# A ring of weight buffers for routed expert tiles: four buffers in place of five, and loads issued in another order

### What does this kernel compute?

```python
def _ffn(x, w1, w2, w3):
    return jax.nn.silu(x @ w1.T) * (x @ w3.T) @ w2.T
shared = jnp.zeros_like(xf)
for i in range(sw1.shape[0]):
    shared = shared + _ffn(xf, sw1[i], sw2[i], sw3[i])
logits = xf @ router_w.T + expert_bias
rw, sel = jax.lax.top_k(logits, TOPK)
rw = jax.nn.softmax(rw.astype(jnp.float32), axis=-1).astype(x.dtype)
onehot = jax.nn.one_hot(sel, E, dtype=x.dtype)
combine = jnp.einsum('tk,tke->te', rw, onehot)
def body(acc, ew):
    e1, e3, e2, cw = ew
    acc = acc + cw[:, None] * _ffn(xf, e1, e2, e3)
    return (acc, None)
out, _ = jax.lax.scan(body, jnp.zeros_like(xf), (w1, w3, w2, combine.T))
out = out + shared
```

### Which lines change?

The ring has four buffers in place of five: the fifth, a slice of `packed["dft"]` with the semaphore of the `moe` load, is dropped. The load for tile i waits until the up-projection of tile i - 4 is done, where it waited for that of tile i - 5. The counts in `sync_tiles` change too: the first four loads of weights, then the rows of half 0, then the weights up to tile 9, the rows of half 1, the weights up to tile 23, the results of half 0, the rest of the weights, the results of half 1. Before, these places were 5, 13 and 25.

```diff
-        w_in = [loaded["ffn0"], loaded["l2"], (masks_loaded, 32), (bias_rows, 48 + 16 * NB), loaded["moe"]]
+        w_in = [loaded["ffn0"], loaded["l2"], (masks_loaded, 32), (bias_rows, 48 + 16 * NB)]
         wtile = [part(tmp2[:].rearrange("p t d -> p (t d)"), 0, 2 * HE), part(tmp2[:].rearrange("p t d -> p (t d)"), 2 * HE, 2 * HE),
-                 part(packed["dft"], 0, 2 * HE), part(packed["dft"], 2 * HE, 2 * HE), part(packed["dft"], 4 * HE, 2 * HE)]
-        AHEAD = len(wtile)
+                 part(packed["dft"], 0, 2 * HE), part(packed["dft"], 2 * HE, 2 * HE)]
...
-                    pe.wait_ge(*past(w_in[i % AHEAD], 16 * (i // AHEAD + 1)))
+                    pe.wait_ge(*past(w_in[i % 4], 16 * (i // 4 + 1)))
...
-                if i >= AHEAD:
-                    sp.wait_ge(*past(tile_up, i - AHEAD + 1))
-                sp.dma_start(wtile[i % AHEAD], A["moe"][:, bass.ds(at, 2 * HE)]).then_inc(w_in[i % AHEAD][0], 16)
+                if i >= 4:
+                    sp.wait_ge(*past(tile_up, i - 3))
+                sp.dma_start(wtile[i % 4], A["moe"][:, bass.ds(at, 2 * HE)]).then_inc(w_in[i % 4][0], 16)
...
-            sync_weights(sp, 0, AHEAD)
+            sync_weights(sp, 0, 4)
             sync_rows_in(sp, 0)
-            sync_weights(sp, AHEAD, 13)
+            sync_weights(sp, 4, 10)
             sync_rows_in(sp, 1)
-            sync_weights(sp, 13, 25)
+            sync_weights(sp, 10, 24)
             sync_back(sp, 0)
-            sync_weights(sp, 25, NT2)
+            sync_weights(sp, 24, NT2)
             sync_back(sp, 1)
```

More of the change, by code:

```diff
@@ L1995, in pe_tiles @@
                         pe.wait_ge(*past(tile_hid, i - 3))
-                    pe.wait_ge(*past(w_in[i % AHEAD], 16 * (i // AHEAD + 1)))
+                    pe.wait_ge(*past(w_in[i % 4], 16 * (i // 4 + 1)))
                     for c in range(4):
-                        ins = nc.tensor.matmul(bank[i % 4][:, c * P:(c + 1) * P], wtile[i % AHEAD][:, c * P:(c + 1) * P],
+                        ins = nc.tensor.matmul(bank[i % 4][:, c * P:(c + 1) * P], wtile[i % 4][:, c * P:(c + 1) * P],
                                                xsT[:, g % 2, (i - i0) * P:(i - i0 + 1) * P], start=True, stop=True)
```

### Where does the old version spend its time?

The page is one execution under the profiler, slowest core; times in us unless marked ns, Lnnn a source line. Parts: engine busy times, 40 slices in busy tenths (PEclk is TensorE's granted clock), DMA queues, the critical chain, the costliest instruction groups (busy, mean ns, idle before and its releaser), DMA issues.

```text
span 517.1 us, 9756 instructions
## 1 busy us (share of the span) xinstructions
PE 448.2 (87%) x3171; PEld 330.7 (64%) x3171; DVE 363.3 (70%) x1329; ACT 280.2 (54%) x891; POOL 214.3 (41%) x242
## 2 busy tenths in 40 slices
PE   3970489999888999998878998999899999699986
PEld 2320489889663467677745654677569997378855
DVE  4799988956568377685379585887673245889675
ACT  2698477641422566663334553666425567779543
POOL 4999996031114540000040155312447758423341
PEclk9665559999999999999997999999999999899999
DMA  7207000000419000000000141000346981100001
GB/s 253 96 1 308 12 1 3 2 1 1 162 40 419 18 2 1 1 2 2 1 0 12 38 114 35 1 2 1 99 129 196 298 271 55 41 0 2 1 0 43
DMA packets 20536, 34.45 MB, mean 67 GB/s; under 512 B 2627, under 2 KB 14083, under 8 KB 19942
## 3 DMA queue, kind: packets, MB, share of 16 engines
q1 hardware_dynamic: 19014, 30.80, 17.8%
q0 software_dynamic: 1472, 3.03, 1.6%
HBM read 29.00 MB, written 6.81 MB: 69 GB/s over the span
## 4 chain that ended last, share of the span: by engine, by line
PE 60%; DVE 14%; POOL 11%; DMA 5%; ACT 4%; issue 3%; SPq 1%; ACTq 0%; DVEq 0%; POOLq 0%
PE bank L270 3%; PE bank L1055 3%; PE bank L2385 3%; PE bank L792 3%; PE bank L1101 3%; PE bank L1082 3%; PE bank L2351 3%; PE bank L1998 2%; PE bank L706 2%; PE bank L1725 2%; DVE arenaB L440 2%; PE bank L1698 2%; PE bank L2375 2%; PE bank L263 2%; PE bank L874 1%
## 5 line engine op out<-in xcount | busy, mean ns | idle before, releaser
L270 PE MATMUL bank<-in_ctx 128*128 128x512 f32 (+2 forms) x130 | 43.5, 464 | 0.0
L219 POOL TENSOR_SCALAR rtmp<-mv 128x4 f32<-128x4 f32 x12 | 3.0, 253 | 95.6 <-DVE mv L198 77.0
L2096 POOL DMA_INDIRECT ys_scratch<-arenaB,home x30 | 28.9, 964 | 10.7 <-ACT arenaB L2055 7.1
L2430 ACT ACTIVATE arenaB<-bank,arenaB 128x77 f32<-128x77 f32 x88 | 27.2, 355 | 7.4 <-DVE arenaB L2471 7.4
L270 PEld LDWEIGHTS bank<-in_ctx 128*128 128x128 f32 x130 | 21.4, 198 | 14.8 <-issue 13.9
L2240 DVE TENSOR_TENSOR in_ffn<-in_dft,bank 128x256 f32<-128x256 f32 x30 | 12.4, 420 | 25.6 <-PE bank L2016 17.7
L1112 DVE TENSOR_REDUCE nmax<-bank 128x1 f32<-128x512 f32 x32 | 20.5, 685 | 13.2 <-PE bank L1055 13.2
L440 DVE MATCH_REPLACE8 arenaB<-arenaB 128x77 f32<-128x77 f32 x128 | 26.8, 223 | 0.0
L1165 ACT ACTIVATE arenaB<-bank,nmax 128x512 f32<-128x512 f32 x32 | 21.7, 683 | 4.3 <-DVE nmax L1112 2.6
L2343 POOL TENSOR_TENSOR arenaB<-arenaB 128x385 f32<-128x385 f32 x8 | 13.4, 1679 | 19.8 <-DVE arenaB L2333 19.8
L277 ACT COPY xnT<-bank 128x512 f32<-128x512 f32 x14 | 8.4, 597 | 24.4 <-PE bank L263 24.4
(11 more groups left out here) (511 smaller groups left out, 1375.7 us busy)
## 6 DMA issues: line engine op xcount, KB each, us to landing
in_dft<-in_moe_dram SPq DMA_DIRECT2D x18, 256.0 KB
arenaA<-in_moe_dram SPq DMA_DIRECT2D x1, 3840.0 KB
tmp<-in_moe_dram SPq DMA_DIRECT2D x12, 256.0 KB
in_dft<-in_dft_dram SPq DMA_DIRECT2D x1, 2048.0 KB, 7.7
in_dft<-in_head_dram SPq DMA_DIRECT2D x1, 2048.0 KB, 7.6
arenaA<-in_l_dram SPq DMA_DIRECT2D x1, 2048.0 KB
xs_scratch<-in_spare_dram SPq DMA_DIRECT2D x2, 975.0 KB
arenaB<-xs_scratch SPq DMA_DIRECT2D x6, 260.0 KB, 4.8
```

The source lines that it names most:

```text
L270: nc.tensor.matmul(bank[into][:, 0:width], ident, packed["ctx"][:, 0:width], start=True, stop=True)
L2096: nc.gpsimd.indirect_dma_start(out=A[f"ys_scratch{b}"], out_offset=bass.IndirectOffsetOnAxis(ap=home[:, b, j:j + 1], axis=0), in_=ys[b][:, ...
L2430: ins = nc.scalar.activation(p3[:, n % 3, h, :], bank3(n, i)[:, (h - h0) * NC:(h - h0 + 1) * NC], ACT.Exp, bias=mx3[:, n % 3, h:h + 1], ac ...
```

### How long did it take before?

| | |
|---|---|
| median of 3 runs | 517.34 us (517.12 to 518.91) |
| profiled execution | 518.91 us, span 517.1 us |
| TensorE matmul busy | 448.2 us, 87% of the span |
| VectorE / ScalarE / GpSimd busy | 363.3 / 280.2 / 214.3 us |
| hardware DMA queue | 30.80 MB, 17.8% of 16 engines over the span |
| 398 to 406 us | PE busy 8.00 of 8.00, DMA share 0.94, 278 GB/s |
| 406 to 414 us | PE busy 6.97 of 8.00, DMA share 0.87, 285 GB/s |
| 414 to 422 us | PE busy 8.00 of 8.00, DMA share 0.85, 254 GB/s |

### Did it help?

The kernel now needs 0.51% more time.

The changed kernel takes 522.70 us (median of 20 runs, 517.72 to 525.64) beside 520.38 us for the kernel before (median of 20, 516.69 to 522.32). The ratio is 1.0051, with a 95% interval of 1.0032 to 1.0070: slower by 0.5%, or 2.7 us (0.0051 x 520.38), with an interval of 1.7 to 3.6 us. The forecast was 521.0 us, in a range of 518.5 to 524.0, and 0.75 for slower by over 0.5%; the interval has values on both sides of that 0.5%. The kernel before had stood at 517.34 us in its first three runs, so the forecast rise of 3.7 us was larger than the measured one.

What follows compares the result with a forecast made beforehand. The prediction took TensorE's routed tiles, almost never waiting, and the last chain through half 0's results to bound the kernel. It summed 517.3 + 2.8 (net delay) + 0.9 (small stalls) = 521.0 us, range 518.5 to 524.0 us.

Steps and rivals of the forecast that it cites:

- The scatter sets when the rows go: SyncE, before half 1's row loads: stands until the last scatter, 3.3 us long, lands; rows go at about 398.0, not 399.33.
- Tile 10 would start 3.9 us late: Tile 10's up-projection: weights issued at 400.5 land 5.15 us later, so it begins at 405.8 in place of 401.94.
- Net 2.8 us at tile 13, with the old wait gone: Tile 13: its old 1.03 us wait for weights goes, leaving 2.8 us of tile 10's 3.9 us delay.
- 0.9 us more in small waits: Four-buffer ring near half 0's read-back, with tile 24's weights queued right behind it: an estimated 0.9 us in small stalls.
- The load of 4.85 us: Loads near half 0's read-back took 4.85 us, beside some 4.3 us between a buffer's release and its use.
- The delay would reach the end: Half 0's results wait for tile 14; the last chain runs through them and TensorE's tiles, so the delay reaches the end.
- The time for the other side: Scatters land early, tile 10's weights land just in time, tile 13's stall is gone, four buffers cost nothing: 516.5 us.
- The ring of four: Weight ring: a load has some 4.3 us between its buffer's release and its use; 0.9 us in small stalls estimated.

### Why was the prediction right, and where its sizes were off?

**The main cause: tile 10's weights stand in SyncE's queue behind a wait and behind the row loads.** The change moved the four loads of half 1's rows (975 KB) from ahead of tile 13's weights to ahead of tile 10's. SyncE issues in order, so it first stood for the last scatter of those rows, then issued the loads, then the weights. (Times of tiles and issues in this part count from the first up-projection of the routed tiles.) In the second of two traces of the changed kernel, in which TensorE's clock did not fall, SyncE stood 2.0 us for the scatter, the rows went at 9.83 us, their four issues and the step to the weights took 3.08 us, and the weights went out at 12.91. With the row loads on ScalarE they went at 9.23. TensorE waited 3.52 and 3.47 us at tile 10 in the two traces, where the only wait of before was 1.03 us, at tile 13. Two runs settle it. With the order changed alone and five buffers kept, tile 10 still waited 3.07 us and the ratio was 1.0037 (1.0012 to 1.0062). With four buffers and the new order, but these row loads issued by ScalarE, the wait at tile 10 was gone and the ratio 0.9995 (0.9969 to 1.0022), beside 1.0051 (1.0032 to 1.0070) for the change. That second run also spread the row loads out and started them later, so which of the two, the other queue or the later start, gives the gain is not shown.

**The scatter sets when the rows go.** The prediction put the rows 9.8 us after the first up-projection (at 398.0 us of the trace), by a scatter of 3.3 us. In the second trace of the changed kernel the scatter took 3.35 us and the rows went at 9.83 us (397.96 - 388.13). Right.

**Tile 10 would start 3.9 us late.** It started 3.92 us late in the first trace (17.63 against 13.71) and 3.63 us in the second (17.34). In the second, the weights went out later than forecast, 12.91 us against 12.3, as the four issues and the step to the weights took 3.08 us against 2.54; but they landed in 4.30 us and not in 5.15. The two errors cancel in part.

**Net 2.8 us at tile 13, with the old wait gone.** The second trace has 21.43 against 18.92, 2.5 us, and no wait at tile 13. Right. The first has 4.4 us there (23.34), as the clock fell.

**0.9 us more in small waits.** Here the sum was too large. Tile 24's weights, behind the read-back of half 0, did come late, and TensorE waited 0.90 and 0.59 us for them in the two traces, so in the second it was 3.2 us late at tile 24 (38.24 against 35.04). But the delay shrank to 2.4 us by tile 28 (44.44 against 42.04): ahead of it TensorE turns the normalised rows of half 0 into `xnT`, and before the change tile 28 began 2.51 us after tile 27, with it 1.78. The prediction did not look for such slack. The term is 0.59 - 0.73, about nothing, in the second trace; in the first, the delay grew from 4.4 us at tile 13 to 4.7 at the end, 0.3 us. The load of 4.85 us from which the term was estimated was the read-back's own; tile 24's weights took 4.68 us.

**The delay would reach the end.** The stage ended 2.4 us later in the second trace (49.60 against 47.20) and 4.7 in the first, and the kernel took 2.7 us more (1.7 to 3.6). Right.

**A cost that was not forecast: TensorE's clock.** In the first trace the granted clock fell to 0.50 after the wait of 3.52 us; tiles 10 to 13 then took 5.71 us (17.63 to 23.34) where they took 4.09 us (17.34 to 21.43) in the second trace, whose wait of 3.47 us was followed by 1.00. It cost 1.6 us when it came; in how many of the runs it came is not known. The fall also followed a wait of 3.07 us (new order, five buffers) and one of 2.74 us (old order, four buffers), and not one of 2.68 us (four buffers, rows ahead of tile 12's weights). What decides it is open. Keeping TensorE busy through the wait brought nothing that could be measured: a ratio of 1.0038 (1.0013 to 1.0063), against 1.0047 (1.0023 to 1.0071) for the changed kernel on the same chip.

**The whole.** The forecast rise was 3.7 us, the measured one 2.7 us (1.7 to 3.6), and the term that was mis-sized is the small waits. The level was off the other way: three runs of the kernel before gave 517.34 us, twenty gave 520.38. From 520.38 the same rise would have given 524.1 us. That 522.70 us lies so well within 518.5 to 524.0 is in part luck, as the two errors have opposite signs, and 1.0051 stands on the edge of the 0.5% that the chances were given for. The time for the other side, 516.5 us, is also 0.2 us off by its own terms: 517.3 less the wait of 1.03 is 516.3.

**The ring of four was priced too low.** The prediction let it cost only near the read-back of half 0's results. With the old places kept and four buffers alone, the ratio was 1.0078 (1.0048 to 1.0109), beside 1.0047 (1.0023 to 1.0071) for the whole change on the same chip: tile 13 waited 2.74 us in place of 1.03, that read-back went out behind weights that wait for one more tile and cost TensorE 1.25 us, and in the profiled execution a fall of the clock cost 1.6 us more. So order and ring do not add up. In the new order four buffers took 522.25 us and five 522.23; with the rows out of SyncE's queue four buffers cost nothing that was measured. But with the rows in the old place the issue of rows and weights behind tile 12's waits for one more tile. A place of the rows that fits one depth of the ring need not fit another.

### What carries over to other kernels?

A transfer that waits holds every transfer behind it on the same issuing engine. Ask of each place in such a list what it stands for and which consumer is next behind it. Keep bulk loads out of a list whose next loads have only a few microseconds of slack: here, with the bulk loads on another engine, spaced out and later, the whole cost went. Count the time of the issues too: four took 2.0 to 2.6 us. When the depth of a ring changes, work the places of the other transfers out again: depth and order together set the slack. And when single executions spread by more than the effect, count the marks of a stage from its first instruction, and judge the whole by the ratio of many runs.

### What did the runs show of the hardware that was not expected?

- The granted clock fell to 0.50 after TensorE waits of 2.74, 3.07 and 3.52 us and not after waits of 3.47 and 2.68 us. The same kernel showed both (3.52 with the fall, 3.47 without).
- The level moved between measurements of one kernel: its first three runs gave a median of 517.34 us, all twenty 520.38.
- With 975 KB of rows on a second hardware queue the DMA engines were as busy (share 1.03 to 1.10) as with all on one (1.08). A 256 KB weight load on the first queue was in use 4.60 us after its issue, about as late as behind rows on one queue (4.30 to 5.62 us to land), while the rows took 5.1 to 6.4 us each. Tile 10's weights came in time because they were issued ahead of the rows (9.23 us after the first up-projection, against 12.91).
- The four row loads took 2.59 us to issue in the second trace of the changed kernel, against 2.06 us before; the third of them alone took 1.00 us.
